# Attention and feed-forward block on eight cores: row bounds asked for three steps later, query transposes in other steps and banks

**Profile.** How to read it: one execution, slowest core, us unless ns; L and a number is a source line. 1 busy time by engine, 2 the same in 40 slices (tenths; PEclk the granted TensorE clock), 3 DMA queues, 4 the chain that set the end, 5 groups by cost and what they waited for, 6 DMA issues and landing times.

```text
span 2177.1 us, 28649 instructions; the slowest of 8 cores (2167.5 to 2177.1 us)
## 1 busy us (share of the span) xinstructions
PE 1997.1 (92%) x10304; PEld 995.4 (46%) x10500; DVE 766.8 (35%) x1737; ACT 576.6 (26%) x803; POOL 150.5 (7%) x218
## 2 busy tenths in 40 slices
PE   1799788888877999999999999999999999999978
PEld 0455555555543444444444444444444444444433
DVE  5686655555542673211111111111111112121205
ACT  1353576677678222100111111101111000000004
POOL 1000000000000000111111111111111000000000
PEclk9899988898889999999999999999999999999989
DMA  9330151111022534444444444444444544444474
GB/s 200 125 117 1 30 88 21 20 21 21 20 49 53 173 136 89 74 75 75 77 78 78 78 78 78 78 78 78 78 77 75 100 75 74 75 77 78 78 195 162
DMA packets 39800, 175.82 MB, mean 81 GB/s; under 512 B 4560, under 2 KB 4944, under 8 KB 32880
## 3 DMA queue, kind: packets, MB, share of 16 engines
q0 software_dynamic: 30592, 121.71, 31.7%
q1 hardware_dynamic: 9072, 52.25, 6.8%
HBM read 278.81 MB, written 16.78 MB: 136 GB/s over the span
## 4 chain that ended last, share of the span: by engine, by line
PE 83%; issue 5%; ACT 5%; DVE 4%; DMA 3%; DVEq 0%; SPq 0%; ACTq 0%; POOLq 0%
PE ps L627 20%; PE ps L604 20%; PE ps L594 20%; PE ps L564 5%; PE ps L506 4%; PE ps L455 4%; PE ps L526 3%; ACT slab L746 3%; PE ps L410 3%; PE ps L400 2%; DMA mask_s<-mask 1%; PE ps L475 1%; ACT ps L754 1%; DMA slab<-xb 1%; DMA slab<-wd_p 1%
## 5 line engine op out<-in xcount | busy, mean ns | idle before, releaser
L594 PE MATMUL ps<-slab 128*128 128x512 bf16 x2007 | 459.8, 379 | 2.2
L604 PE MATMUL ps<-slab 128*128 128x512 bf16 x2007 | 459.8, 379 | 2.2
L627 PE MATMUL ps<-slab 128*128 128x512 bf16 x2007 | 442.1, 380 | 17.0 <-DVE slab L1005 14.8
L1060 DVE SCALAR_TENSOR_TENSOR slab<-ps,slab 128x512 bf16<-128x512 f32 x128 | 96.2, 752 | 701.2 <-PE ps L604 700.6
L627 PEld LDWEIGHTS ps<-slab 128*128 128x128 bf16 x2048 | 200.7, 98 | 258.2 <-issue 17.8
L604 PEld LDWEIGHTS ps<-slab 128*128 128x128 bf16 x2048 | 200.3, 98 | 241.4
L594 PEld LDWEIGHTS ps<-slab 128*128 128x128 bf16 x2048 | 200.3, 98 | 241.4
L802 ACT ACTIVATE slab<-ps,slab 128x512 bf16<-128x512 f32 x128 | 87.9, 687 | 782.8 <-PE ps L594 782.8
L746 ACT ACTIVATE slab<-ps 128x1024 bf16<-128x1024 f32 (+1 forms) x288 | 272.5, 975 | 85.8 <-PE ps L506 81.0
L506 PE MATMUL ps<-slab 65*128 65x512 bf16 (+7 forms) x768 | 179.5, 338 | 53.5 <-ACT slab L746 53.1
L1005 DVE TENSOR_SCALAR slab<-slab 128x2048 bf16<-128x2048 bf16 x192 | 126.2, 691 | 284.0 <-DMA slab<-wd_p 273.5
(11 more groups left out here) (92 smaller groups left out, 1100.4 us busy)
## 6 DMA issues: line engine op xcount, KB each, us to landing
slab<-wg_p POOLq DMA_DIRECT2D x64, 512.0 KB, 5.7
slab<-wu_p POOLq DMA_DIRECT2D x64, 512.0 KB, 7.1
slab<-wd_p POOLq DMA_DIRECT2D x64, 512.0 KB, 6.2
slab<-xb SPq DMA_DIRECT2D x16, 1024.0 KB, 5.3
slab<-wq_p POOLq DMA_DIRECT2D x8, 1024.0 KB, 9.2
slab<-wo_p POOLq DMA_DIRECT2D x4, 2048.0 KB, 25.7
slab<-xown SPq DMA_DIRECT2D x8, 1024.0 KB, 6.9
x2scr<-slab SPq DMA_DIRECT2D x8, 1024.0 KB, 4.8
```

The costliest lines, as they stand in the source:

```text
L594: ins = e.matmul(bank(c, hf * 4 + ib % 2), c.wg[ib % WS][:, dm * 128:(dm + 1) * 128], c.ln3[:, dm * 1024 + hf * 512:dm * 1024 + (hf + 1) * ...
L604: ins = e.matmul(bank(c, hf * 4 + 2 + ib % 2), c.wu[ib % WS][:, dm * 128:(dm + 1) * 128], c.ln3[:, dm * 1024 + hf * 512:dm * 1024 + (hf + ...
L627: return e.matmul(bank(c, DBANK[tt]), c.hdn[:, ic * 1024 + tt * 128:ic * 1024 + (tt + 1) * 128], c.wd[(hq * 16 + ic // 4) % DS][:, (ic % 4 ...
L1060: e.scalar_tensor_tensor(out=c.hdn[:, ib * 1024 + hf * 512:ib * 1024 + (hf + 1) * 512], in0=bank(c, hf * 4 + 2 + ib % 2), scalar=c.usc_s[: ...
```

**Timings so far.**

| What | Before |
|---|---|
| median of 3 runs | 2179.53 us |
| profiled execution, time / span of its slowest core | 2178.71 / 2177.1 us |
| spans of the 8 cores | 2167.5 to 2177.1 us |
| mean granted TensorE clock of the 8 cores | 0.969 to 0.972 |
| TensorE matmuls busy | 1997.1 us (92%) |
| VectorE / ScalarE busy | 766.8 us (35%) / 576.6 us (26%) |
| stretch 213 to 645 us (attention): TensorE / ScalarE / VectorE busy | 357.59 / 296.69 / 233.91 us |
| granted clock in 213 to 645 us / in 760 to 2177 us | 0.89 / 0.99 |

**Computes.**

```python
x = L0_attn_x                                      # (4, 2048, 2048)
x = x + layernorm(attn(layernorm(x), wq, wk, wv, wo))
x = x + layernorm(ffn(layernorm(x), ...))          # silu(x Wg) * (x Wu), then Wd

def attn(x, wq, wk, wv, wo):                       # 32 query heads, 8 key heads, head size 64
    q, k = rope(x @ wq), rope(x @ wk); v = x @ wv  # four query heads share a key head
    scores = einsum('bhqd,bhkd->bhqk', q, k) / 8   # causal mask, softmax over k
    return (softmax(masked(scores)) @ v) @ wo
```

**Patch.**

`bound` is called 8 steps after the start of pieces 3 and 7 in place of 5, and `q_bound` 9 in place of 6. The transposes move from slots 20, 28, 38, 46 to 29, 34, 43, 47, and from bank 7 alone to banks 7, 6, 6, 7. The waits that guard banks 6 and 7 follow.

```diff
-TRSLOT = [20, 28, 38, 46]
+TRSLOT = [29, 34, 43, 47]
+TRBANK = [7, 6, 6, 7]
+BOUND = 8
...
 def tr_bank(g, pp):
-    return 4 + pp % 2 if g == 0 else 7
+    return 4 + pp % 2 if g == 0 else TRBANK[pp]
...
# q_mms
                 e.wait_ge(s.q_rd, g * NP + p - 1)
-                if p % 2 and (g > 1 or p >= 5):
-
-                    e.wait_ge(s.q_ev, g * 4 + (p - 1) // 2 - 1 if p >= 5 else (g - 1) * 4 + 3 + p // 2)
+
+                if g == 1 and p == 0:
+                    e.wait_ge(s.kt_ev, NX)
+                if p == 7:
+                    e.wait_ge(s.q_ev, g * 4 + 1)
+                elif g > 1 and p in (0, 2, 3):
+                    e.wait_ge(s.q_ev, (g - 1) * 4 + (2, 0, 3, 4)[p])
...
# q_trs
-            e.wait_ge(s.q_rd, g * NP + 4 + 2 * pp if pp < 3 or g < NG - 1 else NG * NP)
+            e.wait_ge(s.q_rd, min(g * NP + (6, 7, 9, 10)[pp], NG * NP))
             e.wait_ge(s.q_ev, g * 4 + pp)
...
# ScalarE's loop over the steps i
-                if i == q_slot(g, 4 * hf + 3) + 5:
+                if i == q_slot(g, 4 * hf + 3) + BOUND:
                     bound(g, hf)
...
# VectorE's loop over the steps i
-                if i == q_slot(g, 4 * hf + 3) + 6:
+                if i == q_slot(g, 4 * hf + 3) + BOUND + 1:
                     q_bound(g, hf)
```

**Forecast.** TensorE bounds attention but is stopped by the bounds 14 times, 99 us in all; less 7 us for the bound and 3 us for copies, 89 us are gained, giving 2091 us, between 2082 and 2108 us.

**Effect.** Change in run time: -3.8%.

The changed kernel took 2096.27 us in the median against 2179.53 us before: ratio 0.9618, 95% interval 0.9603 to 0.9633, which is 83.3 us less. Runs in which one die was granted a clearly lower clock than the other are left out of every ratio here.

A forecast was written before the change was run, and what follows sets the result against it.

The forecast's parts named there:

- Moving the Ln three steps later makes its input ready: On ScalarE at the bound: a shift of about 4 us exceeds the mean idle of 2.8 us, so the input is ready.
- The waits of the scores and of the transposes go, and the low clock with them: On TensorE behind each bound: waits of 2.43 and 1.65 us go, and 5.91 us at clock 0.51, costing about 2.9 us.
- The transposes come seven or more steps after the bound: On TensorE: the moved transposes come seven or more slots after the bound and find their column written.
- The transposes' wait as a cost of its own: On TensorE, two steps after the scores' wait: 1.65 us for VectorE's column, counted within 7.0 us an event.
- The loss of 7.1 us times 14: On TensorE at the bounds: 31.3 us between events against 24.2 us undisturbed, 14 times, 99 us in all.
- What comes back: Costs that remain after the change: 7 us for the bound on ScalarE and some 3 us for copies out of banks.
- The term for the bound: On ScalarE: the bound still delays an exponential by about 0.8 us; allowed 0.5 us an event, 7 us in all.
- The term for the copies: Copies out of banks 6 and 7, one step ahead of three pieces a group: 21 waits of 0.1 to 0.2 us, some 3 us.
- The way to a slower kernel: The 21 copy waits or late bounds grow past 4 us and drop the clock: 50 us added, 2229 us; slower 0.01.

**Why the prediction held, and which of its terms were off.**

**The cause.** The kernel became 83.3 us faster because ScalarE no longer waits for VectorE's sums of squares in the middle of its exponentials. ScalarE executes its stream in order; the Ln was placed one step after the rotation that makes its input, and 14 times it sat idle, 2.3 us in the mean, with the next exponential behind it. With only the bound put back to five steps after the start of its piece and the transposes left moved, the kernel took 2171.69 us, 0.9976 of the time before: the transposes' new places bring a quarter of a per cent by themselves, and the rest of the gain needs the bound's later place. With a spare copy of the bound's two functions in the old step, on data that needs no wait, and the real bound late, it took 2101.10 us: what cost the time was the wait, not the work. The prediction named this wait, and its direction followed; its size came near with some luck, as the terms below show.

**Moving the Ln three steps later makes its input ready.** Right, and more than needed: with the bound two steps later the kernel took 2094.60 us, with no wait ahead of any of the 14. The prediction compared 4 us of shift with a mean idle of 2.8 us. That mean was taken over 15 waits with one of 9.7 us, ahead of group 0's second bound, which the change doesn't touch. Without it the mean is (41.7 - 9.7) / 14 = 2.3 us.

**The waits of the scores and of the transposes go, and the low clock with them.** Right. Before, the granted clock was 0.51 in 5.91 us behind a bound, which is TensorE's lower level of 1.2 GHz, and over 7.5 us behind each of the first 13 bounds it was 0.60. Two idles went ahead of it, 2.43 and 1.65 us in the case below, with 0.9 us of matmuls between them:

```profile
423.05 0.60 PE L455 MATMUL ps<-slab 128*128 128x256 bf16 x4
...
429.49 1.06 PE L455 MATMUL ps<-slab 128*128 128x256 bf16 x4
```

The changed kernel has 1.00 throughout the same work. The Trainium skill, "TensorE: Matmul & The Clock Gate", section "What's actually happening", describes a clock gate with two states, 2.4 GHz when busy and 1.2 GHz after idling. The traces agree: four matmuls of 256 columns take 0.60 us ahead of the two idles and 1.06 us behind them, and in these profiles a clock between the levels appears only as the mean over a stretch that holds both.

**The transposes come seven or more steps after the bound.** This was misread for one of the four pairs. The third transposes stand at slot 43, four steps after their bound at slot 39 and three after the column is written. It did no harm: with two steps between column and transposes they waited for no bound either.

**The transposes' wait as a cost of its own.** This was wrong. The prediction added 1.65 us for the transposes to 2.43 us for the scores. With the transposes moved and the bound left in its old step that wait was gone, but the scores of the next step but one waited 1.02 us in its place, the clock fell as before, and an interval shrank from 30.73 to 30.14 us only. Conversely, with the bound late and the transposes two steps behind the written column, in place of seven and three, the kernel took 2091.26 us, no more than the changed kernel. Most of the transposes' wait covered lateness of ScalarE that would have shown elsewhere. Nor was it the bound's value that came late: before, ScalarE had finished the bound at 424.98 us (L739, 0.21 us from 424.77), but VectorE wrote the column only at 428.09 us, behind a product (L969) that itself waited for ScalarE's late reciprocal:

```profile
427.37 0.69 DVE L969 TENSOR_TENSOR slab<-ps,slab 64x512 bf16<-64x512 f32 x1 [1.10 <-ACT slab L758]
428.09 0.20 DVE L925 TENSOR_SCALAR slab<-cg 128x16 bf16<-128x16 f32 x1
```

The sum came out near the truth only since both parts of the change were made together.

**The loss of 7.1 us times 14.** This term was too large. It took one interval, 31.3 us; the mean of the 13 is 30.73 us, so the loss against two undisturbed stretches of 12.1 us is 6.5 us. And there are 13 intervals between 14 bounds: the loss in them was 85 us, where the prediction had 99 us in all, and they hold 81.0 of the 83.3 us gained. Behind the last bound there are no more query pieces to compute, and ScalarE limits the steps: from 565 to 620 us of the changed kernel it is busy 52.13 of 55 us, and the scores wait for it every few microseconds, mostly 1.0 to 1.5 us.

```profile
565.00:620.00 55.00, 42.58 (x254) 19.41 (x252) 17.95 (x62) 52.13 (x66) 0.00 (x0) 1.00 0.49 82
```

So TensorE can turn little of a saving there into time. That the last bound gained little is read from this and was not tried by itself; with the bound six steps after the start of its piece, a fall of the clock in this stretch to 0.59 over 9.43 us cost some 2 us at most.

**What comes back.** The prediction allowed 7 us for the bound's own work on ScalarE and 3 us for the copies out of banks 6 and 7, 0.7 us an interval. Measured is 24.49 - 24.2 = 0.3 us an interval, 4 us. The term for the bound was mis-sized: behind the Ln at 392.25 us TensorE has no listed wait until 399.48 us. The term for the copies was right in size, 2.7 us against 3 us. The views list no wait under 0.2 us, but twelve times in the 13 intervals a query matmul starts 0.14 to 0.27 us late, each time just behind the end of VectorE's copy of transposes (L937). In this case it starts 0.53 us after the product with the values, and elsewhere, with no copy ahead, 0.33 us after it:

```profile
362.64 0.69 DVE L937 COPY slab<-ps 65x1024 bf16<-65x1024 bf16 x1
```

```profile
362.94 0.49 PE L532 MATMUL ps<-slab 128*128 128x256 bf16 x2
363.47 0.60 PE L461 MATMUL ps<-slab 128*128 128x256 bf16 x4
...
387.95 0.49 PE L532 MATMUL ps<-slab 128*128 128x256 bf16 x2
388.28 0.60 PE L461 MATMUL ps<-slab 128*128 128x256 bf16 x4
```

A wait that the prediction did not have came on top: the products with the values wait for masks, 8.4 us in 20 waits. VectorE does the rotation of piece 3 or 7 (2.8 us in this timeline, 387.72 to 390.53) ahead of the mask that the values need next:

```profile
389.31 0.29 DVE L917 TENSOR_TENSOR eye_f<-slab 128x256 bf16<-128x256 bf16 x1
389.70 0.42 DVE L919 TENSOR_REDUCE q<-eye_f 128x4 f32<-128x256 bf16 x1
390.30 0.23 DVE L924 TENSOR_SCALAR cg<-q,kmaxb 128x16 f32<-128x16 f32 x1 [0.18 <-DVE q L919]
390.44 0.35 DVE L967 TENSOR_TENSOR slab<-slab,mask_s 128x128 bf16<-128x128 bf16 x2
```

The values' matmul starts at 390.81 us, when these two masks are done. Before, TensorE stood still for ScalarE in those places and no wait for a mask is listed in the 13 intervals. These waits and the delays by copies are together more than the 4 us, since the stretch of 12.1 us has waits of its own. The kernel with the transposes two steps behind the column bears both out: it has six late query matmuls (1.4 us) and 14 waits for masks (7.1 us), 2.6 us less than the changed kernel, and its 13 intervals are 2.6 us shorter. That the forecast came so near has luck in it. The loss was 14 us too large and the return 6 us too large, and they partly cancelled: forecast 89 us, measured 83.3 us.

**The way to a slower kernel,** late copies or late bounds that drop the clock again, did not appear: the clock is 1.00 and no wait of TensorE from the first bound to the last is longer than 1.41 us.

**What to carry to other kernels.**

- On an engine that executes in order, a small instruction with a late input holds back everything behind it. Give it its place by when its input is ready, plus a step; here two steps (about 2.7 us) were worth 77 us (2171.69 against 2094.60 us), and the third nothing. The Trainium skill, "Perfetto Trace Analysis", section "Optimization Strategy", advises to find the gaps of the contended engine, then what blocks it, and to make those dependencies start sooner or complete faster. Here the trace agrees on the way of looking (the scores' 2.43 us led to ScalarE's 2.34 us and to VectorE's sums), and the cure was to let the consumer come later.
- Do not add up waits that follow one another from one late engine. Removing the second alone moved it: 1.65 us at the transposes became 1.02 us at the scores.
- A view that leaves out short waits does not show that there are none. Compare start to start: twelve delays of 0.14 to 0.27 us stood in no list here and were 2.7 us together.
- Take the loss of a repeated event from all its repetitions (first to last, over the count), not from one, and look at whether the last one stands in a stretch with another limit.

**What the runs showed of the hardware.**

- How little it takes for the clock to fall. With the bound five steps after the start of its piece and the transposes moved, two idles of 2.43 and 1.02 us, with 1.4 us of matmuls between them, put TensorE at 1.2 GHz for about 6 us. With the bound at six steps, idles of up to 0.9 us left the clock at 1.00 through 13 intervals; behind the last bound two idles of 1.42 and 1.03 us, with 0.6 us of matmuls between them, brought it to 0.59 over 9.43 us. The changed kernel has one idle of 1.41 us in the same place, no second near it but one of 0.25 us, and a clock of 1.00 from 562 to 570 us. In its tail idles of mostly 1.0 to 1.5 us come every 4 to 7 us for 55 us, and the clock is 1.00 there too.
- The dependence is a cliff: one step of 1.3 us, 14 times, is 18 us, but the move of the bound from five to six steps brought 67 us (2171.69 to 2104.85 us).
